# Six quantised layers as one pipeline over token tiles

## The diff under test

The six layers become one unrolled program that goes by token tile. Each tile's output has its own PSUM bank, the transposes of a tile are signalled tile by tile, and TensorE's order puts the transposes of tiles 2 and 3 among the next layer's matmuls, and so with the next weight's rank products. The first layer's codes, scales and rank factors are loaded at the end of the attention stage's queue into buffers of their own. The bias is one more matmul per tile (a matrix of selected rows by the six biases, as high and low parts), and the weights carry a factor 7.5 which the normalisation or the final multiply takes out. The root is VectorE's: a guess made from the number's bits and three steps with a reciprocal each, for two tiles at a time (14 small operations). ScalarE normalises out of PSUM. The factors of the rank product lie twice, in partitions 0 to 31 and 32 to 63, and its slices use them in turn. The first weight's low part is made by VectorE; the rest are still GpSimd's. In the attention stage, `y` lies in the memory of `probs`.

```diff
-        y = m.sb("y", [P, NT, D])
+        y = probs[:, :, :, :].rearrange("p h t k -> p h (t k)")
...
+                load_after(sp)
...
+        def load(sp, l):
+            if l >= 2:
+                sp.wait_ge(w_scaled, KT * (l - 1))
+                sp.wait_ge(rank_done, KT * (l - 1))
+            load_layer(sp, l, code[l % 2][:, :, :], scale[l % 2], ranks[l % 2], codes, scales, la, lb, coded[l % 2], ranked[l % 2])
+        def from_codes(pool, l):
+            pool.wait_ge(coded[l % 2], 16 * (KT + 1) * (l // 2 + 1))
+            if l >= 2:
+                pool.wait_ge(w_ready, KT * (l - 1))
+            pool.tensor_scalar(w[:, l % 2, :, :], code[l % 2][:, :, :], 1.0, -7.5, ALU.mult, ALU.add).then_inc(w_coded, 1)
+            pool.wait_ge(w_coded, l + 1)
             for k in range(KT):
-                pool.tensor_tensor(w[:, s, k, :], w[:, s, k, :], scale[:, s, k, :], ALU.mult).then_inc(w_scaled[s], 1)
-        norm(prefetch, None, lambda pool: from_codes(pool, 0, 0, True))
-        ps_l, ps_y, ps_t = m.pb("ps_l", [P, 2, D]), m.pb("ps_y", [P, 2, D]), m.pb("ps_t", [P, KT, TOK])
+                pool.tensor_tensor(w[:, l % 2, k, :], w[:, l % 2, k, :], scale[l % 2][:, k, :], ALU.mult).then_inc(w_scaled, 1)
...
+        def early_pool(pool):
+            pool.memset(as_f32(bias_sb[:, :]), 0.0).then_inc(cleared, 1)
+            pool.tensor_tensor(pick[:, :], ident[:, 0:LAYERS], ident[:, DH:DH + LAYERS], ALU.add).then_inc(pick_ready, 1)
+            pool.wait_ge(pick_ready, 1)
+            for l in range(LAYERS):
+                pool.tensor_copy(picks[:, l, :], pick[:, l:l + 1].to_broadcast([P, P])).then_inc(picks_ready, 1)
+            from_codes(pool, 0)
...
+            from_codes(pool, 1)
+            for l in range(LAYERS - 1):
+                low(l + 1)
+                if l + 2 < LAYERS:
+                    from_codes(pool, l + 2)
...
+            def normalise(l, t):
+                if t % 2 == 0:
+                    act.wait_ge(shift_ready, l + t // 2 + 1)
+                act.activation(z[:, t, :], ps_y[:, t, :], ACT.Identity, bias=shift[:, t:t + 1],
+                               scale=rstd[:, t:t + 1]).then_inc(z_ready, 1)
+            def gelu(l, t):
+                n = NT * l + t
+                act.wait_ge(turned, n + 1)
+                if t >= 2:
+                    act.wait_ge(lo_ready, n - 1)
                 for k in range(KT):
+                    act.activation(zT[:, t % 2, k, :], ps_t[:, n % 2, k, :], ACT.Gelu, bias=beta_sb[:, l // 2, k:k + 1],
+                                   scale=gamma_sb[:, l // 2, k:k + 1]).then_inc(gelu_ready, 1)
+                act.wait_ge(gelu_ready, KT * (NT * (l // 2) + t + 1))
+                act.activation(zT_hi[:, :, tile(t)], zT[:, t % 2, :, :], ACT.Copy).then_inc(hi_ready, 1)
...
+            for l in range(0, LAYERS, 2):
+                if l:
+                    turned_high(l - 1, 3)
+                high(l + 1, 0, 1)
+                if l:
+                    high(l + 1, 2, 3)
+                normalise(l, 0)
+                normalise(l, 1)
+                if l == 0:
+                    high(l + 1, 2, 3)
+                gelu(l, 0)
+                gelu(l, 1)
+                normalise(l, 2)
+                normalise(l, 3)
+                if l + 2 < LAYERS:
+                    high(l + 2, 0, 1)
+                gelu(l, 2)
+                if l + 2 < LAYERS:
+                    high(l + 2, 2, 3)
+                gelu(l, 3)
+                if l + 2 < LAYERS:
+                    for t in range(3):
+                        turned_high(l + 1, t)
...
+            def add_rank(l, *ks):
+                    dve.wait_ge(rank_done, KT * l + k + 1)
+                    dve.wait_ge(w_scaled, KT * l + k + 1)
+                    dve.scalar_tensor_tensor(out=w[:, l % 2, k, :], in0=ps_l[:, k % 2, :], scalar=7.5, in1=w[:, l % 2, k, :],
+                                             op0=ALU.mult, op1=ALU.add).then_inc(w_summed, 1)
...
+            def scale_and_shift(l, i):
+                at = slice(2 * i, 2 * i + 2)
+                for t in (2 * i, 2 * i + 1):
+                    dve.wait_ge(stats_ready, NT * (l // 2) + t + 1)
+                dve.wait_ge(mv_ready, NT * (l // 2) + 2 * i + 2)
+                root_step(dve.tensor_scalar(half[:, at], mv[:, at, 1], 56.25 * EPS, 0.5, ALU.add, ALU.mult))
+                root_step(dve.tensor_scalar(root[:, at].bitcast(I32), half[:, at].bitcast(I32), 0.5, HALF_ROOT, ALU.mult, ALU.add))
+                for _ in range(STEPS):
+                    root_step(dve.reciprocal(part[:, at], root[:, at]))
+                    root_step(dve.tensor_tensor(part[:, at], part[:, at], half[:, at], ALU.mult))
+                    root_step(dve.scalar_tensor_tensor(out=root[:, at], in0=root[:, at], scalar=0.5, in1=part[:, at],
+                                                       op0=ALU.mult, op1=ALU.add))
+                if l:
+                    dve.wait_ge(z_ready, NT * (l // 2 - 1) + 2 * i + 2)
+                root_step(dve.reciprocal(rstd[:, at], root[:, at]))
+                dve.scalar_tensor_tensor(out=shift[:, at], in0=mv[:, at, 0], scalar=-1.0, in1=rstd[:, at],
+                                         op0=ALU.mult, op1=ALU.mult).then_inc(shift_ready, 1)
...
+            def add(l, t):
+                dve.wait_ge(y_done, NT * l + t + 1)
+                dve.scalar_tensor_tensor(out=h[:, t, :], in0=ps_y[:, t, :], scalar=1.0 / 7.5, in1=h[:, t, :],
+                                         op0=ALU.mult, op1=ALU.add).then_inc(h_ready, 1)
...
+            for l in range(0, LAYERS, 2):
+                last = l == LAYERS - 2
+                if l:
+                    add(l - 1, 3)
+                    add_rank(l + 1, 0, 1)
+                statistics(l, 0)
+                if l:
+                    add_rank(l + 1, 2, 3)
+                    turned_low(l - 1, 3)
+                else:
+                    add_rank(l + 1, 0, 1)
+                statistics(l, 1)
+                scale_and_shift(l, 0)
+                if l == 0:
+                    add_rank(l + 1, 2, 3)
+                statistics(l, 2)
+                gelu_low(l, 0)
+                statistics(l, 3)
+                scale_and_shift(l, 1)
+                if not last:
+                    add_rank(l + 2, 0, 1)
+                gelu_low(l, 1)
                 if last:
                     for t in range(NT):
+                        dve.wait_ge(h_ready, NT * (l // 2 - 1) + t + 1)
+                        dve.tensor_tensor(x[:, t, :], x[:, t, :], h[:, t, :], ALU.add).then_inc(xh_ready, 1)
+                    gelu_low(l, 2)
+                    gelu_low(l, 3)
                 else:
+                    add(l + 1, 0)
+                    add_rank(l + 2, 2, 3)
+                    gelu_low(l, 2)
+                    add(l + 1, 1)
+                    gelu_low(l, 3)
+                    turned_low(l + 1, 0)
+                    add(l + 1, 2)
+                    turned_low(l + 1, 1)
+                    turned_low(l + 1, 2)
...
+            def rank_product(l, *ks):
+                    pe.wait_ge(ranked[l % 2], 64 * (l // 2 + 1))
+                    if KT * l + k >= 2:
+                        pe.wait_ge(w_summed, KT * l + k - 1)
+                    r = slice(RANK * (k % 2), RANK * (k % 2) + RANK)
+                    pe.matmul(ps_l[:, k % 2, :], ranks[l % 2][r, 0, P * k:P * k + P], ranks[l % 2][r, 1, :],
+                              start=True, stop=True).then_inc(rank_done, 1)
...
+                        pe.matmul(ps_y[:, t, :], a, v, start=(k == 0 and n == 0), stop=False)
+                if l == 0 and t == 0:
+                    pe.wait_ge(bias_ready, 1)
+                if t == 0:
+                    pe.wait_ge(picks_ready, l + 1)
+                pe.matmul(ps_y[:, t, :], picks[:, l, :], bias_sb[:, :], start=False, stop=True).then_inc(y_done, 1)
...
+            rank_product(0, 0, 1)
+            rank_product(0, 2, 3)
+            for l in range(LAYERS):
                 for t in range(NT):
+                    if t == 0 and 0 < l < LAYERS - 1:
+                        rank_product(l + 1, 0, 1)
+                    linear(l, t)
+                    if l == 0 and t < 2:
+                        rank_product(1, 2 * t, 2 * t + 1)
+                    elif t == 0 and l < LAYERS - 1:
+                        rank_product(l + 1, 2, 3)
+                    if l % 2:
+                        if t < 2:
+                            turn(l - 1, t + 2)
+                        if t and l < LAYERS - 1:
+                            turn(l, t - 1)
                     else:
+                        if t == 0 and l:
+                            turn(l - 1, 3)
+                        if t >= 2:
+                            turn(l, t - 2)
...
+def load_layer(sp, l, code, scale, ranks, codes, scales, la, lb, coded, ranked):
+    sp.dma_start(code, codes[l]).then_inc(coded, 16)
+    for k in range(KT):
```

(183 more changed lines are left out.)

106 lines of the change are left out of this document (24 added, 82 removed).

## The program it belongs to

```python
def _dequant(q, scale):
    w = q.astype(jnp.float32) / 7.5 - 1.0
    return w * jnp.repeat(scale, GROUP, axis=1)

def _qlora_linear(x, q, scale, bias, la, lb):
    w = _dequant(q, scale)
    base = jnp.einsum('btd,od->bto', x, w) + bias
    lora = jnp.einsum('btr,or->bto', jnp.einsum('btd,rd->btr', x, la), lb)
    return base + lora
...
h = x
for blk in range(3):
    i0, i1 = (2 * blk, 2 * blk + 1)
    y = _qlora_linear(h, qweights[i0], scales[i0], biases[i0], lora_a[i0], lora_b[i0])
    y = _layernorm(y, ln_gamma[blk], ln_beta[blk])
    y = jax.nn.gelu(y, approximate=False)
    y = _qlora_linear(y, qweights[i1], scales[i1], biases[i1], lora_a[i1], lora_b[i1])
    h = y + h
return h
...
x = x + _L1_attn_ref(_layernorm(x, axis=-1), L1_attn_Wc, L1_attn_bc, L1_attn_Wo, L1_attn_bo)
x = x + _L1_ffn_ref(_layernorm(x, axis=-1), L1_ffn_qweights, ...)
```

## Baseline

| what | us |
|---|---|
| time, median of 3 (lowest, highest) | 1842.01 (1841.67, 1845.07) |
| the profiled execution: its time, its span | 1842.62, 1840.9 |
| busy over the span: PE, DVE, ACT, POOL | 1630.5, 953.4, 655.3, 259.2 |
| last 40 us slices 1680 to 1720, 1720 to 1760, 1760 to 1800: PE busy | 28.43, 30.49, 30.70 |
| the same slices: granted TensorE clock, share of full speed | 0.65, 0.83, 0.87 |

### Profiler output for the unedited kernel

How to read it: one execution, slowest core, us unless ns; L and a number is a source line. 1 busy time by engine, 2 the same in 40 slices (tenths; PEclk the granted TensorE clock), 3 DMA queues, 4 the chain that set the end, 5 groups by cost and what they waited for, 6 DMA issues and landing times. The chain is left out here.

```text
span 1840.9 us, 31104 instructions
## 1 busy us (share of the span) xinstructions
PE 1630.5 (89%) x13037; PEld 1251.2 (68%) x13037; DVE 953.4 (52%) x1635; ACT 655.3 (36%) x970; POOL 259.2 (14%) x174
## 2 busy tenths in 40 slices
PE   6997868999747999999999999999977999995877
PEld 3455645666546887878787888878765777772555
DVE  3235555766443555556554646465446835524555
ACT  2223333665322343525253334434244222221232
POOL 0003113000130000000000000000002433323741
PEclk9998978999868999999999999999987999996788
DMA  9952064878342120303021221213003221215400
GB/s 347 374 172 92 13 248 172 312 284 290 113 156 72 37 73 19 91 1 91 19 73 37 55 55 44 66 28 86 2 2 126 81 95 67 70 36 167 146 14 24
DMA packets 91356, 195.49 MB, mean 106 GB/s; under 512 B 11201, under 2 KB 46657, under 8 KB 82898
## 3 DMA queue, kind: packets, MB, share of 16 engines
q1 hardware_dynamic: 87538, 181.45, 30.3%
q0 software_dynamic: 3680, 12.06, 2.0%
HBM read 182.47 MB, written 11.01 MB: 105 GB/s over the span
## 5 line engine op out<-in xcount | busy, mean ns | idle before, releaser
L1745 PE MATMUL cross_ps_r<-cross_T_hi,kv_wk_hi 128*128 128x400 f32 (+1 forms) x512 | 185.3, 362 | 16.3 <-ACT cross_keys L1556 10.6
L1639 DVE CUSTOM_DVE_ANT_0 cross_pr<-cross_ps_s,cross_mask 128x400 f32<-128x400 f32 (+2 forms) x256 | 134.6, 570 | 91.8 <-PE cross_ps_s L1765 91.4
L1745 PE MATMUL cross_ps_r<-cross_T_lo,kv_wk_hi 128*128 128x400 f32 (+1 forms) x512 | 178.0, 348 | 0.0
L1745 PE MATMUL cross_ps_r<-cross_T_hi,kv_wk_lo 128*128 128x400 f32 (+1 forms) x512 | 177.6, 347 | 0.0
L1754 PE MATMUL cross_ps_r<-kv_wv_hi,cross_T_hi 128*128 128x512 f32 (+1 forms) x416 | 170.0, 409 | 0.0
L1754 PE MATMUL cross_ps_r<-kv_wv_lo,cross_T_hi 128*128 128x512 f32 (+1 forms) x416 | 163.9, 394 | 0.0
L1556 ACT ACTIVATE cross_keys<-cross_ps_r,cross_bk 128x400 f32<-128x400 f32 (+1 forms) x128 | 76.1, 596 | 246.4 <-PE cross_ps_r L1745 246.4
L1754 PE MATMUL cross_ps_r<-kv_wv_hi,cross_T_lo 128*128 128x512 f32 (+1 forms) x416 | 163.7, 393 | 0.0
L1575 ACT ACTIVATE cross_pT<-cross_ps_r 128x512 f32<-128x512 f32 (+1 forms) x192 | 92.3, 514 | 159.3 <-PE cross_ps_r L1777 158.6
L1629 DVE TENSOR_TENSOR cross_vals<-cross_ps_r,cross_bv 128x512 f32<-128x512 f32 (+1 forms) x104 | 71.6, 689 | 144.1 <-PE cross_ps_r L1754 141.5
L1777 PE MATMUL cross_ps_r<-all_ident,cross_pr 128*128 128x128 f32 (+1 forms) x832 | 120.3, 283 | 14.7 <-DVE cross_pr L1655 9.2
(11 more groups left out here) (326 smaller groups left out, 3164.8 us busy)
## 6 DMA issues: line engine op xcount, KB each, us to landing
moe_raw<-in_w SPq DMA_DIRECT2D x48, 1024.0 KB, 6.3
ctx_raw_T<-in_ctxT SPq DMA_DIRECT2D x24, 1024.0 KB, 14.1
kv_raw_T<-in_ctxT SPq DMA_DIRECT2D x48, 400.0 KB
ctx_rows_first<-in_ctxN SPq DMA_DIRECT2D x8, 1024.0 KB, 9.7
att_raw_v<-in_a_wv SPq DMA_DIRECT2D x8, 1024.0 KB, 5.9
att_raw_o<-in_a_wo SPq DMA_DIRECT2D x16, 512.0 KB, 4.5
kv_raw_T<-in_ctxT SPq DMA_DIRECT2D x16, 402.0 KB
cross_mask<-in_mask SPq DMA_DIRECT2D x16, 400.2 KB, 4.9
```

The source lines that it names most:

```text
L1639: dve.tensor_tensor_reduce(pr[:, h, cols], ps_s[:, h, 0:CHV[c]], neg[:, cols], 1.0, LOW, ALU.add, ALU.max, cmax[:, h, c:c + 1]).then_inc(m ...
L1745: mm = pe.matmul(ps_r[:, at, 0:CHW[c]], w, t, start=(k == 0 and n == 0), stop=(k == KT - 1 and n == 2))
```

## Measured

Change in run time: -1.6%.

The changed kernel takes 1814.43 us (median of 4 executions, 1813.78 to 1817.65) against 1843.11 us for the kernel before in the same comparison (1841.67 to 1845.07). The ratio is 0.9844, 95% interval 0.9828 to 0.9859: 28.7 us, or 1.6%, faster. The forecast was 33 us and 1809 us.

The account below looks back on a forecast made before the run. TensorE was taken to bound the quantised stage, with holes. Gains of 14.5 + 9 + 6 + 9.5 less 5.7 for the bias made 33 us, nearly all on the path: 1809 us, range 1800 to 1821.

Parts of the forecast that it names:

- The start: Quantised stage's first linear layer: codes loaded in the attention stage, paired rank products, low part on VectorE; 1702.49 to 1688, 14.5 us gained.
- The waits: TensorE's waits for normalised tiles and low parts: going by tile cuts 25.2 us to 16, a gain of 9.
- The clock: Linear matmuls after longer holes: 24 take 8.10 us at reduced clock, not 5.69; with short holes 6 us gained.
- The rank products: TensorE's 24 rank products, two per 1.91 us: side by side in two row groups, those outside the start drop by 9.5 us.
- The bias: On TensorE, the bias adds 24 matmuls of 0.24 us, a loss of 5.7 us.
- The rival: Six layers: VectorE's and ScalarE's fixed orders lock onto GpSimd's late weights, each layer some 7 us longer; 1852 us, chance 0.02.

## Looking back

### Why the prediction was right, and where its sum was off

The kernel became 28.7 us faster (ratio 0.9844, interval 0.9828 to 0.9859), and 1814.4 us lie in the forecast range of 1800 to 1821 about 1809. The main cause is that TensorE's time in the quantised stage shrank: that stage took 170.7 us and takes 147.5. It starts its matmuls 13.3 us earlier, waits 7.8 us less between them, and its rank products run two at a time. The forecast put all 33 us into this stage, and it gave 23.1; about 5 us, unforeseen, lie in stages ahead of it, so by luck the total came out nearer than the sum deserved.

- **The start (forecast 14.5 us, measured 13.3, from the earlier codes, the paired rank products and the first low part on VectorE).** Right. The first linear matmul came 32.2 us into the stage and comes at 18.9. Putting the load alone back into its own stage lengthened the stage by 7.8 us, and giving the early load alone to the old kernel shortened it by 9.3. What the forecast didn't see: with its codes early, GpSimd works beside the normalisation, whose four operations then take 5.34 us instead of 1.92.
- **The waits (forecast 25.2 to 16, a gain of 9).** The size was right, 17.4 us are left and 7.8 gained, but not the reason for what is left. The forecast blamed fourteen small operations for the root and VectorE's awaiting GpSimd's weights. There are thirteen, and no wait of TensorE is put down to GpSimd; the small operations take 0.17 us each undisturbed, and up to 1.7 us while a GpSimd operation runs, each stretched one ending within 0.03 us after a GpSimd operation. So the thirteen, 2.6 us with a calm GpSimd, took 9.7 in the third layer. The old kernel paid for the same thing in its first layer, where VectorE's four normalising operations took 6.08 us instead of some 2.2; ScalarE does them now. How much of the 7.8 us comes from going by tile and how much from this was not tested apart. The fixed order has a part in the longest wait, too: from 1740.31 to 1748.96 us TensorE stood before the transposes of the third layer's first tile, although the last tile's low part had been ready since 1735.7 us and its twelve matmuls come next; running them first was not tried. With GpSimd's operations cut to 16 columns (the weights of layers 3 to 6 then incomplete) TensorE's idle time fell to 5.9 us.
- **The clock (forecast 6 us gained, some 1.4 measured).** This is the step that failed: the forecast saw a reduced clock after the longer holes, and "With short holes most of this cost goes." The holes weren't all short; the longest went from 4.7 to 8.7 us, since VectorE stood for GpSimd inside it. The granted clock over the layers rose only from 0.85 to 0.88 of 2.4 GHz, and of TensorE's 2.3 us less busy time the rank products (6.6 less) and the bias (5.7 more) leave some 1.4 us to the clock. At its lower level, 1.2 GHz (granted clock 0.50 from 1702.4 to 1706 us in the trace before), the linear matmuls follow each other every 0.43 us instead of 0.24. After the 8.7 us hole the granted clock was 0.50 until 1751 us, and twelve matmuls took 4.45 us where 3.00 or less is the rule; in the trace before, 24 took 8.10 instead of 5.69 after the slow start. With the long holes taken out by GpSimd operations of 16 columns, the clock stood at 1.00 from 1710 us on, and TensorE's busy time for the same matmuls fell from 106.7 to 98.1 us.
- **The rank products (forecast 9.5 us outside the start).** The mechanism was right: a pair takes 1.06 us instead of 1.91, and putting all on the same partitions again cost the stage 8.8 us. The term was mis-sized: six of the 24 products lay in the old start (7.18 and 3.75 us of its chain), so 18 were left outside at 1.91 us a pair, 17.2 us, and 20 now at 1.06 a pair, 10.6 us. That is 6.6 us, not 9.5.
- **The bias (forecast 5.7 us lost).** Right: 24 matmuls of 0.23 to 0.25 us.
- **The rival (1852 us, VectorE and ScalarE held up by GpSimd's late weights).** It didn't come. GpSimd did hold VectorE up, but by running beside it, not by being late, and at a price (14 us come back with quartered operations) that the other terms exceeded.

The missing 10 us of the stage are thus the clock term (4.6) and the rank term (2.9), with 1.2 us each from the start and the waits. The strongest evidence for what lies behind the first: the changed kernel with each of GpSimd's operations cut into four computes the same, keeps GpSimd busy for 80.5 us instead of 57.6, and takes 1802.9 us where the changed kernel took 1817.4 on that chip; its stage is 132.9 us instead of 147.0.

### What to carry to other kernels

When a chain of tiny VectorE operations is put on the path (here 13 on 2 numbers per partition), look at what GpSimd does at that moment: here each of them but the reciprocals could stand until the GpSimd operation under way ended, and cutting GpSimd's operations into quarters gave back 14 us though it made GpSimd slower. Price a hole of TensorE with the matmuls behind it, since the ones after an 8.7 us hole ran about 1.5 times as long; of 20 us that a calmer GpSimd gave, 8.6 were clock. And when a stage at the end of a long program is changed, compare its own length in the traces, not only the totals: here some 5 of 28.7 us came from elsewhere.

### What the runs showed of the hardware that was not expected

- A VectorE operation on 128 x 2 elements took 0.17 us alone, up to 1.2 us while GpSimd worked on 512 columns at a time, 1.73 us beside an operation on 2048, and 0.18 to 0.40 us beside operations on 128. Each stretched one ended within 0.03 us after a GpSimd operation. Reciprocals of that size (166 ns) and operations with an input in PSUM (0.68 to 0.70 us for 512 columns) kept their time in all traces.
- GpSimd lost far less than VectorE: its four products with the scales took 5.48 us beside VectorE's `last_xn`, against 4.92 beside the small operations of the third layer, while the four `last_xn` went from 1.92 to 5.34 us.
- Cutting GpSimd's products and low parts from 512 to 128 columns made each quarter 0.48 to 0.50 us where a whole one took 1.29 to 1.46, and its busy time over the layers 1.4 times as long (80.5 against 57.6 us).
- Six profiles of the changed kernel and its variants, alike up to the last stage but for the early load, reached it anywhere between 1662.0 and 1670.1 us, two of one kernel at 1665.2 and 1669.8, though the last stage's own length repeated within 0.5 us in those two (147.5 and 147.0).
